# A gated convolution block and a mixture of experts on eight cores: the first loads, the shared expert's first layers, and how expert outputs are stored and summed

## The chip, the cores and the metric

The kernel runs on the 8 cores of one Trainium2 chip. Each core takes 2 of the 16 sequences of 2048 rows and needs nothing from the others. The time is the device time of one execution in microseconds (us), set by the slowest core. The engines are TensorE (PE: matrix products), VectorE (DVE), ScalarE (ACT), GpSimd (POOL) and SyncE (SP, which only issues transfers); 16 DMA engines per core move data.

## What is computed

```python
x = x + layernorm(attn(layernorm(x)))
x = x + layernorm(ffn(layernorm(x)))
# attn: h = rmsnorm(x); decay, gate = sigmoid(h @ Wdecay), sigmoid(h @ Wgate)
#   local = 7-tap causal convolution of h; state = scan(gate * h, decay); mem = h @ Wk @ M.T @ Wmem
#   mixed = x + concat(local, state, mem) @ Wc
#   mixed + silu(rmsnorm(mixed) @ Wg) * (rmsnorm(mixed) @ Wup) @ Wdown
# ffn: scores = sigmoid(x @ gate_W); the best 2 of 8 experts, weights g1, g2 (they sum to 1)
#   expert e: gelu(x @ W1[e] + b1[e]) @ W2[e] + b2[e]
#   out = g1 * y1 + g2 * y2 + gelu(x @ Ws1 + bs1) @ Ws2 + bs2
```

D is 1024, the hidden sizes are 4096 (feed-forward) and 512 (experts).

## The kernel before, in words

A core has 32 tiles of 128 rows (NT), in 8 blocks of 4 tiles (NB, block = 512 rows), 4 blocks a sequence (NF). The program is written out engine by engine (`sync_program`, `gpsimd_program`, `tensor_program`, `vector_program`, `scalar_program`); each engine works strictly in the written order and waits on semaphores, so a wait holds up all that stands behind it on its engine.

*Head and first stage.* SP loads four x tiles (xr), then 16 constants with one semaphore (consts_in), then four more x tiles. POOL issues the weights as casting transfers, WdV and WgV (decay and gate) in two column halves each (L513, L514), then WkV, WmV, M_b, Wc3V, Wc1V, Wc2V and small ones. DVE waits for all 16 constants before its first work (L1056, the identity matrix eye_b), then makes row statistics, and after POOL's powers (block_rstd) the 56 diagonals of the convolution (L1107), which TensorE's first transpose (L720) waits for, since all count on dve_setup. ACT normalizes (hn), TensorE transposes, ACT copies out (hT); then for each of 8 channel groups come the decay and gate products (L773) and the convolution (L783), and at last the output products with Wc1V and Wc2V (L814). *The feed-forward* (L871, L892) streams weights through a ring of 5 buffers; behind it the rows are normalized again (xnr), transposed (xnT), stored as scr_xn and scr_xnT, and the result so far goes to the output y.

*Expert stage.* Routing sorts the rows by expert into 39 jobs of 128 slots a sequence (TJ), 78 in all (NJ). A job n gathers its rows (xg, POOL, L595), transposes them, makes hidden (L971) and output (L995); ACT copies the output into yev[n % 2] (take_y, L1502), and SP stores it at once as rows of scr_y, in slot order (L499). From n = 44 (SUM_AT) on, the sums of the first sequence are made beside the jobs, one tile per two jobs: POOL gathers the two expert rows of each row of the tile from scr_y (load_sum, L665, two transfers of 512 KB), TensorE makes the shared expert's second layer (shared_out, L942 and L944), DVE sums (L1341, L1344) and takes statistics (L1348), POOL makes the scale (sum_scale, L672 to L677), ACT normalizes (applied, L1515), and POOL adds the tile onto y by an accumulating transfer (add_out, L684). The tiles of the second sequence follow behind the last job in the same way, with 5 buffers (yb1L, yb2L).

*The shared expert's first layer* (shared_in, L916, 32 products a block; ACT's gelu into hsT, take_shared L1486) is made for blocks 0 to 3 ahead of the jobs, for blocks 4 to 7 behind them, each ahead of its four tiles, from Ws1L and xsL loaded then.

## Time and profile before

| what | us |
|---|---|
| median of 3 runs (lowest, highest) | 2697.49 (2696.95, 2703.33) |
| the profiled execution's own time | 2712.05 |
| its span, first to last instruction (core 6, the slowest) | 2710.5 |
| spans of the 8 cores | 2678.7 to 2710.5 |
| PE, DVE, ACT, POOL busy in the span | 2493.8, 1069.4, 749.1, 443.2 |

Times in the profile are counted from the span's start. A timeline row gives start, duration, engine, line, operation, tiles (out<-in) and count, and in brackets how long the engine was idle before it and what ended that. "us to landing" of a transfer is from its issue to the semaphore.

### The profile page before, as it was taken

What the parts mean: (1) busy time and instruction counts of PE and PEld (TensorE: products, weight loads), DVE (VectorE), ACT (ScalarE), POOL (GpSimd) and SP (SyncE); (2) the same over time, 40 slices, a digit from 0 to 9 for tenths busy, and PEclk for the clock granted to TensorE, in tenths of its full rate; (3) what the DMA queues carried; (4) which work ended last, traced back from release to release, by engine and by line L of the source; (5) the groups of instructions that cost most, each with busy time, mean ns of one, the idle gap of its engine ahead of it and who ended that gap; (6) DMA issues with size and microseconds to landing.
All of it is one profiled execution on the core that took longest, in us unless ns stands there. A gap on an engine that the chain in (4) does not pass through costs nothing.

```text
span 2710.5 us, 36527 instructions; the slowest of 8 cores (2678.7 to 2710.5 us)
## 1 busy us (share of the span) xinstructions
PE 2493.8 (92%) x12409; PEld 1162.6 (43%) x12650; DVE 1069.4 (39%) x1789; ACT 749.1 (28%) x1181; POOL 443.2 (16%) x724
## 2 busy tenths in 40 slices
PE   1999999999999999999999999999998899998753
PEld 0444444444444444444444444444443455444211
DVE  2766666676221413314133251431413231443243
ACT  1545555554210111201112011020111444444221
POOL 2011111000100201101001010010111122444244
PEclk9999999999999999999999999999999999999876
DMA  9488887614874795887978979785675556889776
GB/s 183 80 123 140 140 141 124 112 65 123 195 193 145 238 238 195 238 204 231 215 215 226 219 222 234 236 251 188 237 271 211 197 178 180 239 243 225 221 178 147
DMA packets 183233, 517.83 MB, mean 191 GB/s; under 512 B 48391, under 2 KB 96135, under 8 KB 154000
## 3 DMA queue, kind: packets, MB, share of 16 engines
q1 hardware_dynamic: 92784, 327.92, 38.2%
q0 software_dynamic: 89984, 185.46, 35.3%
q8 instruction: 110, 1.80, 0.3%
q10 hardware_dynamic: 288, 2.10, 0.2%
q14 instruction: 67, 0.55, 0.1%
HBM read 446.58 MB, written 160.43 MB: 224 GB/s over the span
## 4 chain that ended last, share of the span: by engine, by line
PE 76%; DVE 8%; DMA 6%; issue 4%; POOL 2%; ACT 2%; SPq 1%; DVEq 0%; POOLq 0%; ACTq 0%
PE pp L871 32%; PE pp L892 16%; PE pp L814 6%; PE pp L773 5%; PE pp L971 4%; PE pp L995 4%; PE pp L783 2%; DVE cd L1091 1%; DVE st_f L1098 1%; DMA xg<-scr_xn,TOK 1%; PE pp L720 1%; PE pp L953 1%; PE pp L916 1%; DVE bns L1064 1%; PE pp L944 1%
## 5 line engine op out<-in xcount | busy, mean ns | idle before, releaser
L871 PE MATMUL pp<-h2Tin,ring 128*128 128x512 bf16 x4014 | 909.9, 388 | 10.9 <-DVE h2Tin L1173 3.7
L871 PEld LDWEIGHTS pp<-h2Tin,ring 128*128 128x128 bf16 x4096 | 406.9, 99 | 510.1 <-issue 96.0
L1473 ACT ACTIVATE slu<-pp 128x512 f32<-128x512 f32 x256 | 152.9, 597 | 1064.1 <-PE pp L871 1064.0
L892 PE MATMUL pp<-ring,gT 128*128 128x512 bf16 x2001 | 439.8, 379 | 2.6
L1300 DVE TENSOR_TENSOR gT<-slu,pp 128x512 bf16<-128x512 f32 x256 | 176.1, 688 | 583.0 <-PE pp L871 579.9
L892 PEld LDWEIGHTS pp<-ring,gT 128*128 128x128 bf16 x2048 | 199.8, 98 | 239.7
L1314 DVE TENSOR_TENSOR zb<-zb,pp 128x512 f32<-128x512 f32 x64 | 44.0, 688 | 373.8 <-PE pp L892 373.8
L605 POOL TENSOR_SCALAR rz<-mvz 128x1 f32<-128x1 f32 x32 | 7.1, 221 | 923.3 <-DVE mvz L1148 923.3
L971 PE MATMUL pp<-page,xgT 128*128 x620 | 153.4, 391 | 4.6 <-issue 3.2
L995 PE MATMUL pp<-page,hgT 128*128 x617 | 147.3, 379 | 2.7 <-ACT yev L1502 2.2
L773 PE MATMUL pp<-hT,WdV 128*128 128x512 bf16 x502 | 120.4, 379 | 3.1 <-ACT hT L1391 2.6
L773 PE MATMUL pp<-hT,WgV 128*128 128x512 bf16 x500 | 120.3, 379 | 0.6
L814 PE MATMUL pp<-Wc1V,locT 128*128 128x512 bf16 x497 | 113.8, 379 | 7.5 <-ACT kT L1433 5.8
L1331 DVE COPY xgT<-pp 128x1024 bf16<-128x1024 bf16 x78 | 53.8, 690 | 159.5 <-PE pp L953 159.5
L814 PE MATMUL pp<-Wc2V,stT 128*128 128x512 bf16 x503 | 115.1, 379 | 0.5
L595 POOL DMA_INDIRECT xg<-scr_xn,TOK x78 | 78.4, 1005 | 179.0 <-PE pp L953 160.3
L783 PE MATMUL pp<-hT,diags 128*128 128x512 bf16 x439 | 106.8, 379 | 0.5
L1134 DVE SCALAR_TENSOR_TENSOR xr<-pp,NMRc,xr 128x512 f32<-128x512 f32 x64 | 44.5, 746 | 126.6 <-PE pp L814 125.7
L995 PEld LDWEIGHTS pp<-page,hgT 128*128 128x128 bf16 x624 | 61.2, 98 | 77.3 <-issue 6.4
L971 PEld LDWEIGHTS pp<-page,xgT 128*128 128x128 bf16 x624 | 62.5, 100 | 69.1 <-issue 10.4
L916 PE MATMUL pp<-xsL,Ws1L 128*128 128x512 bf16 x126 | 37.8, 466 | 52.4 <-ACT hsT L1486 44.1
L1502 ACT COPY yev<-pp 128x512 f32<-128x512 f32 x156 | 84.2, 596 | 6.1 <-DMA scr_y<-yev 6.0
(195 smaller groups left out, 2478.6 us busy)
## 6 DMA issues: line engine op xcount, KB each, us to landing
ring<-scr_w SPq DMA_DIRECT2D x192, 1024.0 KB, 8.4
scr_y<-yev SPq DMA_DIRECT2D x78, 512.0 KB, 4.3
xr<-x SPq DMA_DIRECT2D x32, 512.0 KB, 8.9
scr_mix<-xr SPq DMA_DIRECT2D x32, 512.0 KB, 3.1
zb<-scr_mix POOLq DMA_DIRECT2D x32, 512.0 KB, 10.4
xb<-x POOLq DMA_DIRECT2D x32, 512.0 KB, 7.8
scr_e<-W POOLq DMA_DIRECT2D x16, 1024.0 KB, 61.4
y<-zb POOLq DMA_DIRECT2D x32, 512.0 KB, 6.7
```

Of the source, the lines that this page charges most:

```text
L595: pool.indirect_dma_start(out=xg[n % NXG][:], out_offset=None, in_=scr_xn[s], in_offset=bass.IndirectOffsetOnAxis(ap=TOK[s][:, n % TJ:n % ...
L773: i = pe.matmul(bank(b0), wv[:, kc, c * P:(c + 1) * P], hT[:, kc, HP:HP + FT], start=(kc == 0), stop=(kc == DC - 1))
L783: i = pe.matmul(bank(4 + c % 2), diags[:, idx * P:(idx + 1) * P], hT[:, c, HP - s:HP + FT - s], start=(s == 0), stop=(s == 6))
L814: i = pe.matmul(half(pt, hh), lhs, half(rhs, hh), start=(kc == 0), stop=(kc == 17))
L871: i = pe.matmul(bank(2 * (fc % 2) + kind), wv[:, kc, (fc % 4) * P:(fc % 4 + 1) * P], src[:, kc, :], start=(kc == 0), stop=(kc == DC - 1))
L892: i = pe.matmul(bank(4 + tt), gT[:, 8 * q + fc, tt * P:(tt + 1) * P], wv[:, fc, :], start=(q == 0 and fc == 0), stop=(q == 3 and fc == 7))
L916: i = pe.matmul(bank(2 + hc % 2), wv[:, kc, hc * P:(hc + 1) * P], src[:, kc, :], start=(kc == 0), stop=(kc == DC - 1))
L971: i = pe.matmul(bank(1), xgT[n % 2][:, kc, :], page[kc][:, bass.ds(v * H, H)], start=False, stop=(kc == DC - 1))
L995: i = pe.matmul(half(pp[2], hh), hgT[:, hc, :], page[8 + 2 * hc + hh][:, bass.ds(v * FT, FT)], start=(hc == 0), stop=(hc == 3))
L1300: v.tensor_mul(gT[:, fc, :], slu[fc % 2][:], bank(2 * (fc % 2) + 1)).then_inc(ff_ready, 1)
L1473: s.activation(slu[fc % 2][:], bank(2 * (fc % 2)), AF.Silu).then_inc(silu_ready, 1)
L1502: s.copy(half(yev[n % 2], hh), half(pp[2], hh)).then_inc(y_copied, 1)
```

## The change

The constants are split: eye_f and four column constants (cw_c, n1w, bd_c, bg_c) are issued from ACT's queue with semaphores of their own (eye_in, cols_in), the other 12 stay on SP. WdV and WgV are cast in one transfer each, full rows. The second four x tiles wait for WgV. The first transpose waits for eye_b alone, a channel's convolution for its own diagonals. ACT makes a one-column activation ahead of its first normalization.

All eight first layers of the shared expert are made ahead of the jobs, in the order SHARED (blocks 4, 5, 6, 0, 1, 2, 3, 7), from two xs buffers, the last from xnT; the results of blocks 4 to 7 are stored in scr_hs by ACT and loaded back by SP into hsT as its four buffers come free. What was loaded for them behind the jobs (Ws1L, xsL) is gone, and xnT of block 7 is no longer stored.

Expert outputs are scattered by POOL (scatter_y) to row k * 2048 + token of scr_y, by a table DST which routing makes beside TOK; empty slots get an index out of bounds and are skipped. A tile's two expert rows are then one plain load of 1 MB on SP, its residual a plain load from y (xo, one buffer beside the jobs, five behind them), DVE adds it, and SP stores the result. The buffer space at the start of the on-chip memory, which belongs to POOL's transfers (dynamic_dma_scratch_size), goes from 16 KB to 8 KB. The slot tables SL1 and SL2 are gone.

```diff
-SB0 = 16512
+SCRATCH = 8192
+SB0 = SCRATCH + 128
...
+NYP = 3
+NYL = 5
+SHARED = [4, 5, 6, 0, 1, 2, 3, 7]
...
+    nc = bass.Bass("TRN2", target_bir_lowering=False, dynamic_dma_scratch_size=SCRATCH)
...
+    scr_y = [scratch(f"scr_y{s}", [2 * T, D], F32) for s in range(NSEQ)]
+    scr_hs = scratch("scr_hs", [NF, P, 4 * FT], BF16)
...
-            for dst, src in ((eye_f[:], eye_i), (n1w[:], n1w_i), (n2w[:], n2w_i), (bd_c[:], bd_i),
-                             (bg_c[:], bg_i), (cw_c[:], cw_i), (sscol[:], ss_i),
+            for dst, src in ((n2w[:], n2w_i), (sscol[:], ss_i),
                              (mscol[:], ms_i), (rscol[:], rs_i), (bcb[:], bc_i), (wrev[:, 0], wrev_i),
-                             (mask[:], mask_i), (full[:, 0], full_i), (jrow[:, :, 0], jrow_i), (pcol[:], pcol_i), (bs1c[:], bs1_i)):
+                             (mask[:], mask_i), (full[:, 0], full_i), (fullk[:, :, 0], fullk_i), (jrow[:, :, 0], jrow_i), (pcol[:], pcol_i), (bs1c[:], bs1_i)):
                 sp.dma_start(out=dst, in_=src).then_inc(consts_in, 16)
+            w.wait_ge(wz_in[1], 16)
             for tt in range(TPF):
                 load_x(TPF + tt)
 
...
-            def load_xs(b, dst):
-                w.wait_ge(xnT_out, 16 * (b + 1))
-                sp.dma_start(out=dst, in_=scr_xnT[b]).then_inc(xs_in[b % 2], 16)
+            def load_xs(k):
+                if k >= 2:
+                    w.wait_ge(sh1_acc, 4 * (k - 1))
+                w.wait_ge(xnT_out, 16 * (SHARED[k] + 1))
+                sp.dma_start(out=xs[k % 2][:], in_=scr_xnT[SHARED[k]]).then_inc(xs_in[k % 2], 16)
...
+            for k in (2, 3, 4):
+                load_xs(k)
...
-            store_xnT(NB - 1)
+            for k in (5, 6):
+                load_xs(k)
             w.wait_ge(logit_acc, NB)
-            w.wait_ge(xnT_out, 16 * NB)
+            w.wait_ge(sh1_acc, 4 * NB)
             sp.dma_start(out=Ws2V[:], in_=scr_e[17].rearrange("p (c n) -> p c n", c=4)).then_inc(ws2_in, 16)
 
...
-                sp.dma_start(out=scr_y[n // TJ][(n % TJ) * P:(n % TJ + 1) * P, :], in_=yev[n % 2][:]).then_inc(y_st[n % 2], 16)
...
+            def load_sum(i):
+                s, t = i // NTILE, i % NTILE
+                if NYP <= i < NTILE or i >= NTILE + NYL:
+                    k = i - (NYP if s == 0 else NYL)
+                    w.wait_ge(y_stored[k % NYL], 16 * (k // NYL + 1))
+                src = scr_y[s].rearrange("(k t p) d -> t p k d", k=2, p=P)[t]
+                sp.dma_start(out=sum_buf(i)[:], in_=src).then_inc(yp_in[i % NYL], 16)
+
+            def load_residual(i):
+                if i < NTILE:
+                    w.wait_ge(out_ready, i)
+                elif i - NTILE >= NYL:
+                    w.wait_ge(out_ready, i - NYL + 1)
+                sp.dma_start(out=res_buf(i)[:], in_=rows(y_out, i)).then_inc(xo_in[i % NYL], 16)
+
+            def store_out(i):
+                w.wait_ge(out_ready, i + 1)
+                sp.dma_start(out=rows(y_out, i), in_=sum_buf(i)[:, 0]).then_inc(y_stored[i % NYL], 16)
+
+            x1_landed(w)
+            w.wait_ge(tok_ready, 2)
+            y_rows_landed(w, 0)
+            load_sum(0)
+            load_residual(0)
+            load_sum(1)
+            for i in range(NTILE):
+                if i + 2 < NTILE:
+                    load_sum(i + 2)
+                store_out(i)
+                if i + 1 < NTILE:
+                    load_residual(i + 1)
+                if i % TPF == TPF - 1:
+                    j = i // TPF
+                    w.wait_ge(sh2_acc, 2 * (i + 1))
+                    w.wait_ge(hs_out, 16 * NF)
+                    w.wait_ge(hs_in, 16 * j)
+                    sp.dma_start(out=hsT[j][:].rearrange("p c n -> p (c n)"), in_=scr_hs[j]).then_inc(hs_in, 16)
             w.wait_ge(h_acc, NJ)
-            load_xs(5, xsL[1][:])
-            for b in (6, 7):
-                w.wait_ge(sh1_acc, 4 * (b - 1))
-                load_xs(b, xsL[b % 2][:])
+            for i in range(NTILE, NTILE + NYL):
+                load_residual(i)
+            y_rows_landed(w, 1)
+            for i in range(NTILE, NTILE + NYL):
+                load_sum(i)
+            for i in range(NTILE, NT):
+                store_out(i)
+                if i - 1 >= NTILE and i - 1 + NYL < NT:
+                    load_residual(i - 1 + NYL)
+                    load_sum(i - 1 + NYL)
+            for i in range(NYL):
+                w.wait_ge(y_stored[i], 16 * ((NT + NYL - 1 - i) // NYL))
...
-            for h in range(2):
-                cs = slice(h * FT, (h + 1) * FT)
-                pool.dma_start(out=WdV[:, :, cs], in_=kcn(Wdecay[:, cs])).then_inc(wz_in[h], 16)
-                pool.dma_start(out=WgV[:, :, cs], in_=kcn(Wgate[:, cs])).then_inc(wz_in[h], 16)
+            pool.dma_start(out=WdV[:], in_=kcn(Wdecay)).then_inc(wz_in[0], 16)
+            pool.dma_start(out=WgV[:], in_=kcn(Wgate)).then_inc(wz_in[1], 16)
...
-            def load_sum(i):
-                s, t = i // NTILE, i % NTILE
-                y1, y2, landed, _ = sum_bufs(i)
-                last = (s + 1) * TJ
-                for k in range(2):
-                    w.wait_ge(y_st[k], 16 * ((last + 1 - k) // 2))
-                if s == 0:
-                    w.wait_ge(tok_ready, 2)
-                    if i >= 3:
-                        w.wait_ge(y_added[i % 3], 16 * (i // 3))
-                    if i >= 2:
-                        w.wait_ge(sum2_ready, i - 1)
-                else:
-                    w.wait_ge(h_acc, NJ)
-                    if t >= 5:
-                        w.wait_ge(y_addedL[t % 5], 16 * (t // 5))
...
-                for y, SL in ((y1, SL1), (y2, SL2)):
-                    pool.indirect_dma_start(out=y[:], out_offset=None, in_=scr_y[s],
-                                            in_offset=bass.IndirectOffsetOnAxis(ap=SL[s][:, t:t + 1], axis=0)
-                                            ).then_inc(landed, 16)
...
+            top_row = pool.to_reg(2 * T - 1)
+
+            def scatter_y(n):
+
+                w.wait_ge(y_copied, 2 * (n + 1))
+                s = n // TJ
+                pool.indirect_dma_start(
+                    out=scr_y[s], out_offset=bass.IndirectOffsetOnAxis(ap=DST[s][:, n % TJ:n % TJ + 1], axis=0),
+                    in_=yev[n % 2][:], in_offset=None, bounds_check=top_row, oob_is_err=False
+                ).then_inc(y_st[n % 2], 16)
 
...
-                pool.dma_start(out=rows(y_out, i), in_=sum_bufs(i)[0][:], accum_op=ALU.add).then_inc(done, 16)
...
+            for n in range(NJ + 2):
+                if n >= 2:
+                    scatter_y(n - 2)
...
-            w.wait_ge(dve_setup, N_SETUP)
+            w.wait_ge(eye_ready, 1)
...
-                    if F == 0:
-                        w.wait_ge(wz_in[c // 4], 32)
...
+                        w.wait_ge(wz_in[b0 % 2], 16)
...
+                    w.wait_ge(diag_ready, 7 * min(F * DC + c + 1, DC))
...
-            for b in range(NF - 1):
-                shared_in(b, Ws1V, xs[b % 2])
+            for k in range(NB - 2):
+                shared_in(k)
             turn_xn(NB - 1)
-            shared_in(NF - 1, Ws1V, xs[1])
+            shared_in(NB - 2)
             logits(NB - 1)
+            shared_in(NB - 1)
...
-                                    cw_c[:, idx:idx + 1]).then_inc(dve_setup, 1)
+                                    cw_c[:, idx:idx + 1]).then_inc(diag_ready, 1)
...
+                    w.wait_ge(hs_out, 16 * NF * s)
...
+                    own.step(v.tensor_scalar(used[:], tokf[:], 1.0, 4.0 * T, ALU.is_lt, ALU.mult))
+                    own.step(v.tensor_scalar_add(tokf[:], tokf[:], -2.0 * T))
+                    own.sync()
+                    own.step(v.tensor_scalar(late[:], tokf[:], float(T), -float(T), ALU.is_ge, ALU.mult))
+                    own.step(v.tensor_tensor(DST[s][:], used[:], tokf[:], ALU.add))
+                    own.sync()
+                    own.step(v.tensor_add(tokf[:], tokf[:], late[:]))
+                    own.sync()
+                    v.tensor_scalar_max(TOK[s][:], tokf[:], 0.0).then_inc(tok_ready, 1)
...
+                else:
+                    w.wait_ge(normed_ready, i + 1)
+                    w.wait_ge(xo_in[i % NYL], 16 * (i // NYL + 1))
+                    v.tensor_add(y1, y1, res_buf(i)[:]).then_inc(out_ready, 1)
...
-            w.wait_ge(consts_in, 16 * 16)
-            w.wait_ge(dve_setup, 9)
+            s.dma_start(out=eye_f[:], in_=eye_i).then_inc(eye_in, 16)
+            for dst, src in ((cw_c[:], cw_i), (n1w[:], n1w_i), (bd_c[:], bd_i), (bg_c[:], bg_i)):
+                s.dma_start(out=dst, in_=src).then_inc(cols_in, 16)
+            w.wait_ge(dve_setup, N_SETUP)
+            own.step(s.activation(hn[:, 0, 0:1], zerosF[:, 0:1], AF.Identity, scale=zerosF[:, 0:1]))
+            own.sync()
             normed(0)
+            w.wait_ge(cols_in, 16 * 4)
...
+            def take_shared(k):
+                b = SHARED[k]
+                dst = hsT[b % NF] if k < NB - 1 else hsS
+                if NF - 1 <= k < NB - 2:
...
+                if b >= NF:
+                    w.wait_ge(hs_ready, 4 * (k + 1))
+                    w.wait_ge(hs_out, 16 * (b - NF))
+                    s.dma_start(out=scr_hs[b - NF], in_=dst[:].rearrange("p c n -> p (c n)")).then_inc(hs_out, 16)
```

TensorE around the start of the expert stage, before (xs and xnr are normalized rows, xg the gathered ones; L892 is the feed-forward, L720 the transposes of block 7, L833 the router's product):

```order
L892 MATMUL pp<-ring_132,gT 128x512 x32
L916 MATMUL pp<-xs_150,Ws1V 128x512 x32
L916 MATMUL pp<-xs_151,Ws1V 128x512 x32
L916 MATMUL pp<-xs_150,Ws1V 128x512 x32
L720 MATMUL pp<-eye_b,xnr 128x128 x32
L916 MATMUL pp<-xs_151,Ws1V 128x512 x32
L833 MATMUL pp<-gateW_b,xnT 128x8 x32
L953 MATMUL pp<-eye_b,xg_145 128x128 x8
```

And with the change (the lines are shifted: L915, L942, L743, L856 and L981 answer to L892, L916, L720, L833 and L953):

```order
L915 MATMUL pp<-ring_131,gT 128x512 x32
L942 MATMUL pp<-xs_149,Ws1V 128x512 x32
L942 MATMUL pp<-xs_150,Ws1V 128x512 x32
L942 MATMUL pp<-xs_149,Ws1V 128x512 x32
L942 MATMUL pp<-xs_150,Ws1V 128x512 x32
L942 MATMUL pp<-xs_149,Ws1V 128x512 x32
L942 MATMUL pp<-xs_150,Ws1V 128x512 x32
L743 MATMUL pp<-eye_b,xnr 128x128 x32
L942 MATMUL pp<-xs_149,Ws1V 128x512 x32
L856 MATMUL pp<-gateW_b,xnT 128x8 x32
L942 MATMUL pp<-xnT,Ws1V 128x512 x32
L981 MATMUL pp<-eye_b,xg_144 128x128 x8
```

Eight groups of 32 products stand now between the feed-forward and the first gathered rows, for four; the last follows the router's product.

POOL within two jobs of the summed part, before (L595 gathers a job's rows, L665 a tile's expert rows, L684 accumulates into y):

```order
L595 DMA xg_145<-scr_xn,TOK_81 128x1024
L665 DMA yb_2_179<-scr_y,SL_0_90 128x1024
L665 DMA yb_1_181<-scr_y,SL_0_92 128x1024
L684 DMA y<-yb_0_177 128x1024
L595 DMA xg_146<-scr_xn,TOK_81 128x1024
L672 TENSOR_SCALAR ro<-mvo 128x1
L674 TENSOR_TENSOR ro<-ro,neghalf 128x1
L675 TENSOR_SCALAR nmo<-mvo 128x1
L677 TENSOR_TENSOR nmo<-nmo,ro 128x1
L595 DMA xg_147<-scr_xn,TOK_81 128x1024
```

And with the change (L649 gathers a job's rows, L708 scatters a job's outputs):

```order
L708 DMA scr_y<-yev_173,DST_92 4096x1024
L649 DMA xg_144<-scr_xn,TOK_82 128x1024
L708 DMA scr_y<-yev_174,DST_92 4096x1024
L649 DMA xg_145<-scr_xn,TOK_82 128x1024
L716 TENSOR_SCALAR ro<-mvo 128x1
L718 TENSOR_TENSOR ro<-ro,neghalf 128x1
L719 TENSOR_SCALAR nmo<-mvo 128x1
L721 TENSOR_TENSOR nmo<-nmo,ro 128x1
```

Per two jobs two scatters take the place of two gathers and an accumulating store.

SP behind the last job, with the change (before, two issues of xsL stood here): the residuals xoL and sums ypL of five tiles, then a store, a residual and a sum in turn.

```order
L524 DMA xoL_188<-y 128x1024
L524 DMA xoL_189<-y 128x1024
L524 DMA xoL_190<-y 128x1024
L524 DMA xoL_191<-y 128x1024
L524 DMA xoL_192<-y 128x1024
L517 DMA ypL_183<-scr_y 128x2x1024
L517 DMA ypL_184<-scr_y 128x2x1024
L517 DMA ypL_185<-scr_y 128x2x1024
L517 DMA ypL_186<-scr_y 128x2x1024
L517 DMA ypL_187<-scr_y 128x2x1024
L528 DMA y<-ypL_183 128x1024
L528 DMA y<-ypL_184 128x1024
L524 DMA xoL_188<-y 128x1024
L517 DMA ypL_183<-scr_y 128x2x1024
```

## Rows read from the trace of the kernel before

**Rows 1.** The page, parts 4 and 5: the chain by engine; ACT's copies of expert outputs

```profile
PE 76%; DVE 8%; DMA 6%; issue 4%; POOL 2%; ACT 2%; SPq 1%; DVEq 0%; POOLq 0%; ACTq 0%
...
L1502 ACT COPY yev<-pp 128x512 f32<-128x512 f32 x156 | 84.2, 596 | 6.1 <-DMA scr_y<-yev 6.0
```

**Rows 2.** Timeline of the head

```profile
34.09 0.23 DVE L1056 CAST eye_b<-eye_f 128x128 bf16<-128x128 f32 x1 [31.92 <-DMA bs1c<-bs_c]
...
43.83 11.05 DVE L1107 TENSOR_SCALAR diags<-eye_f,cwcol 128x128 bf16<-128x128 f32 x56
...
63.02 1.89 PE L773 MATMUL pp<-hT,WgV 128*128 128x512 bf16 x8
```

**Rows 3.** Windows: us; PE, PEld, DVE, ACT, POOL busy (x); PEclk; DMA share; GB/s

```profile
2070.80:2115.20 44.40, 34.43 (x189) 16.76 (x191) 22.99 (x37) 16.14 (x25) 13.56 (x26) 0.91 0.80 284
...
2321.00:2537.30 216.30, 193.46 (x1108) 93.91 (x1129) 86.66 (x128) 92.91 (x152) 93.99 (x136) 0.96 0.87 226
2537.30:2710.50 173.20, 82.13 (x298) 28.59 (x304) 66.96 (x96) 33.24 (x36) 76.19 (x112) 0.74 0.68 180
```

**Rows 4.** DMA issues of the head: KB each, median us to landing

```profile
xr<-x SPq DMA_DIRECT2D x4, 512.0 KB, 8.3
...
Wc1V<-Wc POOLq DMA_DIRECT2D x1, 2048.0 KB, 74.3
Wc2V<-Wc POOLq DMA_DIRECT2D x1, 2048.0 KB, 85.7
```

**Rows 5.** Tile WgV, its issues and min/median/max to landing

```profile
L514 POOL DMA_DIRECT2D WgV<-Wgate x2: 911/922/932, 2.8 to 4.5; - x2
...
DMA to landing us min/median/max: 27.1/36.7/46.4
```

**Rows 6.** Timeline of PE at the first output products

```profile
116.57 3.61 PE L814 MATMUL pp<-Wc1V,locT 128*128 128x512 bf16 x16 [1.04 <-ACT YV L1442]
```

**Rows 7.** Timeline at the start of the expert stage

```profile
2090.90 8.47 PE L916 MATMUL pp<-xs,Ws1V 128*128 128x512 bf16 x31 [4.71 <-DMA xs<-scr_xnT]
...
2103.78 3.40 PE L720 MATMUL pp<-eye_b,xnr 128*128 128x128 bf16 x32 [4.42 <-DVE xnr L1168]
...
2106.97 7.30 PE L916 MATMUL pp<-xs,Ws1V 128*128 128x512 bf16 x31
```

**Rows 8.** Waits of 2320 to 2540: us in total, times, longest

```profile
DVE yb L1341 <- DMA yb<-scr_y,SL: 67.0, 9, 11.0
...
POOL yb L665 <- DMA y<-yb: 26.1, 6, 7.5
```

**Rows 9.** Waits of 2537 to 2711

```profile
PE pp L916 <- ACT hsT L1486: 44.1, 3, 15.6
```

**Rows 10.** Timeline of DVE in the end, two tiles' first sums

```profile
2567.00 1.41 DVE L1341 SCALAR_TENSOR_TENSOR yb1L<-yb1L,G,pp 128x512 f32<-128x512 f32 x2
...
2571.53 1.41 DVE L1341 SCALAR_TENSOR_TENSOR yb1L<-yb1L,G,pp 128x512 f32<-128x512 f32 x2
```

**Rows 11.** Timeline: DVE's add of two tiles in on-chip memory

```profile
2075.71 1.23 DVE L1155 TENSOR_TENSOR zb<-zb,xb 128x1024 f32<-128x1024 f32 x1 [0.17 <-DVE zb L1151]
```

**Rows 12.** Timeline of POOL in the end

```profile
2547.07 1.06 POOL L665 DMA_INDIRECT yb1L<-scr_y,SL  x1 [16.27 <-DMA scr_y<-yev]
...
2568.64 1.21 POOL L677 TENSOR_TENSOR nmo<-nmo,ro 128x1 f32<-128x1 f32 x1
...
2580.14 0.19 POOL L677 TENSOR_TENSOR nmo<-nmo,ro 128x1 f32<-128x1 f32 x1
```

**Rows 13.** DMA issues of 2200 to 2320

```profile
scr_y<-yev SPq DMA_DIRECT2D x27, 512.0 KB, 3.9
...
yb<-scr_y,SL POOLq DMA_INDIRECT x4, 6.2
```

**Rows 14.** Line L595 in 2130 to 2320: ns min/median/max, first and last start

```profile
L595 POOL DMA_INDIRECT xg<-scr_xn,TOK x43: 945/947/1042, 2131.5 to 2318.3; - x43
```

**Rows 15.** Windows of 10 us in the end

```profile
2550.00:2560.00 10.00, 7.34 (x33) 3.10 (x33) 0.00 (x0) 3.06 (x4) 5.34 (x6) 0.84 0.98 338
```

More of the change, by code:

```diff
@@ L1273, in route @@
                 elif step == 10:
-                    for k in range(2):
-                        own.step(v.tensor_tensor(ont[:, k, :, 0], *spread(
-                            ont[:, k, :, 0], full[:].rearrange("p o t -> p t o")), ALU.mult))
+                    part = ont[:, :, :, 0].rearrange("p k t j -> p (k t) j")
+                    own.step(v.tensor_tensor(part, *spread(part, fullk[:]), ALU.mult))
                 elif step < ROUTE_STEPS:
@@ L1361, in vector_program @@
                     route(1, ROUTE_STEPS)
-                if SUM_AT <= n < SUM_AT + 2 * NTILE:
-                    summed((n - SUM_AT) // 2, (n - SUM_AT) % 2)
+                i, odd = (n - SUM_AT) // 2, (n - SUM_AT) % 2
+                if 0 <= i < NTILE:
+                    summed(i, odd)
+                if 1 <= i <= NTILE and not odd:
+                    summed(i - 1, 2)
             for i in range(NTILE, NT):
```

152 lines of the change are left out of this document (66 added, 86 removed).

## The prediction

> **What bounds the kernel now.** I read the chain of waits first, then the stretches of the program, and then the places where the diff changes something. TensorE holds 76% of the chain [rows 1], nearly all of it in the two middle stages, which the diff leaves alone. So the change can only pay where TensorE waits: the head, the start of the expert stage, and the end. In the head DVE idles 31.9 us for the last of 16 constants, the 56 diagonals it makes then end at 54.9, ahead of the first transpose, and the first gate product comes at 63.0 [rows 2]. The start of the expert stage takes 44.4 us (2070.8 to 2115.2). In the summed part of it (2321 to 2537.3) TensorE is busy 193.5 of 216.3 us with the DMA engines at 0.87; behind the last expert it is busy 82 of 173.2 us [rows 3].
>
> The sum is made against the profiled execution, 2712.05 us (span 2710.5). That is 14.6 above the median of the runs, 2697.49; I carry the difference over to the median. About 0.3% (8 us) is what a measurement of this kernel can tell from no change.
>
> **The head.** The stats no longer wait for the last constant but for four x tiles, which land 8.3 us (median) after issues at 1.1 to 2.5 [rows 4], and for the identity matrix, now from ACT's queue: some 13. From the cast of the identity matrix to the first diagonal takes 9.7 us (34.1 to 43.8), from the last diagonal to the first gate product 8.1 (54.9 to 63.0) [rows 2], and the normalization, hidden beside the diagonals today and bounded by their 11.0, some 5 between them: 36 to 42. The diagonals themselves now lie beside this. Then the weights decide. Today the first half of WgV lands at 2.8+27.1 = 29.9, with as much of WdV, and the second at 4.5+46.4 = 50.9 [rows 5]. A full-row cast of 2 MB takes 12.3 us: Wc2V lands 85.7-74.3 later than Wc1V, plus the 0.9 between their issues [rows 4, 5]. The next x tiles now wait behind WgV, so WgV comes whole at 29.9+12.3 = 42: gain 21. The next user is the first output product at 116.6 [rows 6], which needs Wc2V, the sixth issue behind WgV's second (4.5+6 x 0.9 = 9.9, and 85.7): 95 or 96. No gain above 21.5 can be kept. I take **-20**; ends -22, and -12 if WgV still lands at 51. At nothing I cost the diagonals, which end before WgV lands, and the delayed x tiles: DVE wants them two channels after WgV.
>
> **The start of the expert stage.** Four groups of 32 products move here from the end. 31 of them took 7.3 us [rows 7], so 4 x 7 = 28. They fill the 4.4 us wait for xnr. Against that, two xs buffers now serve seven loads: the third waits 4.7 us today [rows 7], the fifth should wait 2, and the sixth some 5, since SP issues it behind three 1 MB pages, at 338 GB/s [rows 15] 3.1 us each. Copying out hsT is ACT's and SP's and lies beside this. **+31**; ends +24 (no new wait) and +38 (4.7 at each of three more loads).
>
> **The summed part of the expert loop.** The outputs now go out by 78 indirect stores on POOL, in token order; the sums come by plain 1 MB loads on SP, and the accumulate becomes a load, a DVE add and a store. TensorE's idle here is 22.8 us. DVE waits 67.0 us for gathered rows, and POOL holds those gathers back 26.1 us for the accumulating stores before them [rows 8]. Both waits go; what is late next is the residual, of one buffer only, and xg behind the same DMA load, since the bytes hardly fall. DVE's extra add of 1.23 us [rows 11] per two jobs hides behind the shared product. **-14**; ends 0 and -23.
>
> **The end.** Today each block's first layer waits for ACT, which normalizes the four tiles before it: 44.1 us in three waits [rows 9]. This goes with the groups. After it: sum loads may start 9.8 us behind the last expert product (2547.1) [rows 12], 2.3 later with a scatter (gathers of 512 KB land after 6.2, the plain stores after 3.9 [rows 13]): 12. The first load lands in 6. DVE's period is 4.5 us a tile (2567.0, 2571.5) and gains an add of 1.23 [rows 10, 11], 0.1 between: 5.9 x 16 = 94. The last tile's POOL, ACT, DVE and store add 8. With 3 for unevenness: 123, for 173.2. DMA moves 2 MB a tile, 31 MB after five residuals loaded early; at 338 GB/s, reached by plain gathers here [rows 15], 92 us, just beside DVE's 94. At the summed part's rate, 226/0.87 = 260 GB/s [rows 3], it is 119, an end of 139. **-50**; ends -34 and -55.
>
> **Sum**: -20+31-14-50 = -53: 2659 for the profiled execution, **2644** for the median.
>
> **Rivals** (times for the median).
> *A. DMA bounds both last parts.* Bytes per tile hardly change: summed part 0, end -34: -20+31+0-34 = -23, 2674. For it: 0.87 busy [rows 3] leaves little. Against: the waits there are for queued gathers behind accumulating stores [rows 8], and plain transfers run at 338 GB/s [rows 15].
> *B. The scatter holds yev (slower).* ACT may copy outputs n only when scatter n-2 has landed. Copying is 2 x 0.6 us [rows 1], POOL's turn 0.3. A pair of jobs before the sums takes 8.9 (43 gathers from 2131.5 to 2318.3, 4.45 apart [rows 14]), so the landing may take 8.9-1.5 = 7.4. The nearest rows are 6.2 (gather) and 3.9 (store) [rows 13]. Beyond 7.4 each us costs one a pair, some 20 pairs; with 9.8 before the sums that is 2.4 x 20 = 48, and with 12.5 in them, where a pair takes 216.3/17 = 12.7, 1.3 x 17 = 22: -53+70 = +17, 2714.
> *C. DVE holds POOL up.* A POOL product of 0.19 us takes 1.21 where it starts beside one of DVE's sums [rows 12], and the scatters are issued on POOL. With 2.7 of such holds a scatter lands after 8.9: 1.5 over, x 20 pairs = 30: -23, 2674. Against: 43 xg gathers, each issued beside a DVE copy, took 0.95 us at the median and 1.04 at most [rows 14].
> By the Trainium skill (SBUF — State Buffer, "A bandwidth-pool intuition that's wrong"), a DMA from GpSimd's software path of some 620 ns takes some 3100 beside a DVE copy, since descriptors wait for the shared port. That rule speaks against moving 78 stores from SP to POOL, and would make 2674 of 2644. The trace agrees for POOL's own product (1.21 for 0.19), not for its gathers.
> *D. Half the descriptor space.* SCRATCH falls from 16 KB to 8. If POOL's 13 casts no longer fit, it stops until WdV has landed (30), the statistics' power comes at 30 for 19, the first product at 46 for 42, and the five casts of a block may hold it again: +4 to +15, 2653. No row shows such a stop.
>
> **Chances.** Forecast 0.68, A 0.13, B 0.07, C 0.07, D 0.05. The likeliest case alone spans -22+24-23-55 = -76 to -12+38+0-34 = -8, so 2621 to 2689; the extremes of all four terms together are unlikely, and A, C and D lie inside. I give 2621 to 2686. Faster by over 0.3%: 0.87 (a part of A and the upper end of the forecast fall short); same 0.06; slower 0.07.
>
> **What would show it.** First gate product near 42 and first output product near 96. First transpose of gathered rows near 2126 (2115.2-20+31). In the summed part fewer than 12 us of TensorE idle, and no wait of ACT yev on the scatter; scatter landings under 7.4 us before the sums. From the last expert product to the end 123 us, DVE busy near 90 of them. Wrong would make it: WgV at 50; scatter landings over 8 us; DVE's period over 7 us at the end, waiting for yp or xo.

## The result, and the profile after

The changed kernel takes 0.9859 of the time of the kernel before, 95% interval 0.9836 to 0.9883: 38 us less, at 2659. The forecast was 2644, 53 us less. So the sign and the range held, and over a quarter of the gain was missing. The profiled execution took 2659.12 us (span 2657.6, core 6). In the profile of before, cores 4 to 7 were granted 0.98 of the clock in the feed-forward, for 1.00 on cores 0 to 3, and are 25 us longer there, so lengths of stages are compared by the median over cores 0 to 3 alone. A stage ends at the first or last matrix product of its kind:

| stage (us), ends at | before | after | difference | forecast |
|---|---|---|---|---|
| head: first gate product | 63.0 | 48.5 | -14.5 | -20 |
| first output product | 54.0 | 54.1 | +0.1 | 0 |
| first stage: first feed-forward product | 577.4 | 581.7 | +4.3 | 0 |
| feed-forward: last product | 1349.2 | 1348.7 | -0.5 | 0 |
| start of the expert stage: first transpose of gathered rows | 44.5 | 79.6 | +35.1 | +31 |
| jobs before the sums: first shared output product | 207.2 | 204.2 | -3.0 | 0 |
| summed part: last expert product | 212.0 | 204.4 | -7.6 | -14 |
| end | 175.9 | 124.3 | -51.6 | -50 |

The differences add up to -37.7, the time that was measured. The -3.0 of the jobs before the sums is no wait that went: TensorE's busy time fell from 201.5 to 197.8 us, at a granted clock of 0.99 for 0.98, and its idle time rose from 5.9 to 6.9. The chain of waits by engine, beside [rows 1]:

```profile
PE 80%; DMA 6%; issue 6%; DVE 4%; ACT 1%; POOL 1%; SPq 1%; DVEq 0%; another core or an unknown queue 0%; POOLq 0%; ACTq 0%
```

DVE's share of the chain fell from 8% to 4%. The head's timeline on core 6 (start, duration, line, operation; in brackets the idle time before it and what ended it), and last the landings of WdV and WgV, beside [rows 2, 5]:

```profile
9.95 0.64 POOL L577 DMA_DIRECT2D prow<-prow_i  x1
31.22 0.54 POOL L578 DMA_DIRECT2D b1z<-b1z  x1 [20.63 <-issue]
32.40 0.24 POOL L605 TENSOR_SCALAR ve<-mv 128x4 f32<-128x4 f32 x1
...
35.84 4.64 ACT L1428 ACTIVATE hn<-xr,NMSc,S1c 128x1024 bf16<-128x1024 f32 x4 [30.11 <-DVE NMSc L1108]
46.77 2.50 PE L795 MATMUL pp<-hT,WdV 128*128 128x512 bf16 x8 [2.58 <-ACT hT L1437]
49.06 3.01 PE L795 MATMUL pp<-hT,WgV 128*128 128x512 bf16 x8
...
WdV<-Wdecay POOLq DMA_DIRECT2D x1, 2048.0 KB, 29.3
WgV<-Wgate POOLq DMA_DIRECT2D x1, 2048.0 KB, 42.1
```

The x statistics end on DVE at 16.5. POOL, whose next work is their power, waits for nothing that the profile shows, stands 20.6 us before its twelfth load and begins the power at 32.4. The first WdV product comes at 46.8, not where the weights would allow it. WgV had landed at 2.8+42.1 = 44.9, WdV at 1.6+29.3 = 30.9: POOL goes on 0.3 us after WdV has landed, and on each of the other seven cores 0.3 or 0.4 us after it. The first output product then came at 103.73, for 116.57 before [rows 6] and 95 or 96 forecast.

The start of the expert stage on core 6, beside [rows 7]; first what SP issues there, then TensorE:

```profile
2043.29 20.92 SPq L465 DMA_DIRECT2D xs<-scr_xnT  x3
2074.77 2.46 SPq L459 DMA_DIRECT2D page<-scr_e  x3
2077.34 1.06 SPq L465 DMA_DIRECT2D xs<-scr_xnT  x2
...
2059.76 17.91 PE L942 MATMUL pp<-xs,Ws1V 128*128 128x512 bf16 x80
2090.35 9.79 PE L942 MATMUL pp<-xs,Ws1V 128*128 128x512 bf16 x32 [12.68 <-DMA xs<-scr_xnT]
...
2101.98 6.85 PE L942 MATMUL pp<-xs,Ws1V 128*128 128x512 bf16 x31
```

Windows of the jobs before the sums, the summed part and the end (us; PE, PEld, DVE, ACT, POOL busy; granted clock; DMA share; GB/s), beside [rows 3], and waits in the summed part, beside [rows 8]:

```profile
2116.70:2325.80 209.10, 199.88 (x1321) 107.03 (x1342) 52.90 (x101) 99.11 (x180) 89.41 (x88) 0.98 0.53 169
2325.80:2533.40 207.60, 188.09 (x1108) 91.50 (x1129) 105.89 (x144) 92.62 (x152) 91.48 (x128) 0.99 0.86 267
2533.40:2657.60 124.20, 67.58 (x175) 16.73 (x176) 85.21 (x112) 22.69 (x20) 34.57 (x65) 0.62 0.80 270
```

```profile
DVE yp L1377 <- DMA yp<-scr_y: 15.3, 3, 6.1
...
DVE yp L1392 <- DMA xo<-y: 13.6, 7, 4.1
...
ACT yev L1562 <- DMA scr_y<-yev,DST: 9.1, 7, 3.4
```

DVE's 67 us of waits for gathered rows are down to 15.3, but 13.6 for the one residual buffer are new, and TensorE still idles 207.6-188.1 = 19.5 us on core 6, for 22.8 before and fewer than 12 forecast. Core 6 is no typical core here: the median over cores 0 to 3 is 20.1 before and 13.5 after, 6.6 of the 7.6 us that the stage got shorter. ACT waits 9.1 us for the scatter, where the forecast had no such wait. The DMA engines stay at 0.86.

The end, DVE's timeline (beside [rows 10, 11]), and last TensorE's wait at the ninth tile:

```profile
2549.17 1.41 DVE L1377 SCALAR_TENSOR_TENSOR ypL<-ypL,G,pp 128x512 f32<-128x512 f32 x2 [21.22 <-DMA ypL<-scr_y]
...
2601.98 0.75 DVE L1377 SCALAR_TENSOR_TENSOR ypL<-ypL,G,pp 128x512 f32<-128x512 f32 x1 [6.59 <-PE pp L972]
...
2609.34 1.40 DVE L1377 SCALAR_TENSOR_TENSOR ypL<-ypL,G,pp 128x512 f32<-128x512 f32 x2
...
2615.00 1.40 DVE L1377 SCALAR_TENSOR_TENSOR ypL<-ypL,G,pp 128x512 f32<-128x512 f32 x2
...
2644.45 1.40 DVE L1377 SCALAR_TENSOR_TENSOR ypL<-ypL,G,pp 128x512 f32<-128x512 f32 x2
...
2653.20 1.23 DVE L1392 TENSOR_TENSOR ypL<-ypL,xoL 128x1024 f32<-128x1024 f32 x1 [3.01 <-ACT ypL L1575]
...
2599.47 0.58 PE L970 MATMUL pp<-b2s,GT 9*128 9x512 bf16 x1 [18.06 <-ACT GT L1553]
```

The first sum starts 15.8 us after the last expert product (2533.4), the sixteenth 95.3 later at 2644.45, and 13.1 follow: 124.2. A tile takes 5.66 (2609.34 to 2615.00). At the ninth tile DVE stands 6.6 us and then 1.6 more for TensorE, which itself had waited for the second half of the transposed gates (GT).

### The profile page after: what moved, and what is told of

Read it like the earlier page. It is cut to its first block, busy times and chain, and to the rows that moved or that the text cites. A ratio compares the mean times of both kernels' runs of the same rounds, so it can differ in the third digit from the quotient of the medians.

```text
span 2657.6 us, 36648 instructions; the slowest of 8 cores (2639.3 to 2657.6 us)
## 1 busy us (share of the span) xinstructions
PE 2480.3 (93%) x12410; PEld 1153.2 (43%) x12650; DVE 1107.7 (42%) x1825; ACT 749.8 (28%) x1182; POOL 439.2 (17%) x704
## 4 chain that ended last, share of the span: by engine, by line
PE 80%; DMA 6%; issue 6%; DVE 4%; ACT 1%; POOL 1%; SPq 1%; DVEq 0%; another core or an unknown queue 0%; POOLq 0%; ACTq 0%
PE pp L894 32%; PE pp L915 17%; PE pp L837 8%; PE pp L795 7%; PE pp L999 4%; PE pp L1023 3%; PE pp L806 3%; DMA y<-yp 1%; PE pp L743 1%; DMA scr_y<-yev,DST 1%; PE pp L972 1%; PE pp L981 1%; SPq L416 1%; DMA xo<-y 1%; PE pp L814 1%
## 5 line engine op out<-in xcount | busy, mean ns | idle before, releaser
L894 PE MATMUL pp<-h2Tin,ring 128*128 128x512 bf16 x4014 | 883.4, 380 | 10.6 <-DVE h2Tin L1203 3.7
L894 PEld LDWEIGHTS pp<-h2Tin,ring 128*128 128x128 bf16 x4096 | 400.0, 98 | 490.3 <-issue 9.9
L915 PE MATMUL pp<-ring,gT 128*128 128x512 bf16 x2001 | 439.8, 379 | 2.6
L915 PEld LDWEIGHTS pp<-ring,gT 128*128 128x128 bf16 x2048 | 199.4, 98 | 240.2
L1023 PE MATMUL pp<-page,hgT 128*128 x617 | 148.9, 383 | 11.0 <-ACT yev L1562 10.6
L1367 DVE COPY xgT<-pp 128x1024 bf16<-128x1024 bf16 x78 | 53.8, 690 | 158.4 <-PE pp L981 158.3
L708 POOL DMA_INDIRECT scr_y<-yev,DST x78 | 87.7, 1124 | 193.8 <-ACT yev L1562 174.1
L1023 PEld LDWEIGHTS pp<-page,hgT 128*128 128x128 bf16 x624 | 61.4, 98 | 87.1 <-issue 18.4
L649 POOL DMA_INDIRECT xg<-scr_xn,TOK x78 | 78.3, 1003 | 71.1 <-PE pp L981 47.3
```

What stands on the lines that cost most here:

```text
L649: pool.indirect_dma_start(out=xg[n % NXG][:], out_offset=None, in_=scr_xn[s], in_offset=bass.IndirectOffsetOnAxis(ap=TOK[s][:, n % TJ:n % ...
L708: pool.indirect_dma_start(out=scr_y[s], out_offset=bass.IndirectOffsetOnAxis(ap=DST[s][:, n % TJ:n % TJ + 1], axis=0), in_=yev[n % 2][:], ...
L894: i = pe.matmul(bank(2 * (fc % 2) + kind), wv[:, kc, (fc % 4) * P:(fc % 4 + 1) * P], src[:, kc, :], start=(kc == 0), stop=(kc == DC - 1))
L915: i = pe.matmul(bank(4 + tt), gT[:, 8 * q + fc, tt * P:(tt + 1) * P], wv[:, fc, :], start=(q == 0 and fc == 0), stop=(q == 3 and fc == 7))
L1023: i = pe.matmul(half(pp[2], hh), hgT[:, hc, :], page[8 + 2 * hc + hh][:, bass.ds(v * FT, FT)], start=(hc == 0), stop=(hc == 3))
```

## The experiments

Lengths of stages in us, median over cores 0 to 3 of each kernel's profiled execution, and the ratio to the kernel before from timed runs:

| run | head | to output | first stage | start | jobs | summed | end | ratio (95%) |
|---|---|---|---|---|---|---|---|---|
| before | 63.0 | 54.0 | 577.4 | 44.5 | 207.2 | 212.0 | 175.9 | 1 |
| b_ring8 | 75.2 | 53.9 | 583.7 | 43.2 | 207.6 | 212.0 | 174.3 | 1.0035 (1.0017, 1.0053) |
| b_head | 44.9 | 55.4 | 576.8 | 43.4 | 207.7 | 212.6 | 175.6 | 0.9909 (0.9883, 0.9935) |
| after | 48.5 | 54.1 | 581.7 | 79.6 | 204.2 | 204.4 | 124.3 | 0.9859 (0.9836, 0.9883) |
| a_ring10 | 44.0 | 55.5 | 583.9 | 80.8 | 205.5 | 206.7 | 123.6 | 0.9861 (0.9831, 0.9892) |
| a_accum | 48.8 | 53.8 | 582.0 | 79.7 | 208.2 | 201.5 | 123.2 | 0.9870 (0.9845, 0.9895) |
| a_nores | 49.0 | 54.1 | 581.6 | 82.2 | 203.9 | 192.2 | 117.4 | 0.9778 (0.9739, 0.9816) |
| a_noadd | 47.9 | 54.5 | 583.7 | 80.9 | 207.0 | 208.3 | 118.3 | 0.9838 (0.9800, 0.9877) |
| a_gather | 48.5 | 54.1 | 582.9 | 81.0 | 204.5 | 216.9 | 133.6 | 0.9946 (0.9924, 0.9968) |
| a_acc14x | 43.5 | 56.0 | 576.3 | 68.7 | 207.4 | 203.5 | 124.1 | 0.9808 (0.9752, 0.9865) |
| a_y3 | 44.0 | 56.1 | 585.3 | 69.7 | 203.0 | 205.2 | 122.6 | 0.9783 (0.9738, 0.9828) |
| a_gt | 44.4 | 55.2 | 576.3 | 68.4 | 205.3 | 204.7 | 124.5 | 0.9780 (0.9722, 0.9837) |
| a_small | 44.8 | 55.8 | 584.0 | 68.3 | 203.8 | 204.8 | 123.8 | 0.9815 (0.9775, 0.9855) |

My theory after reading the two traces: the smaller buffer space of POOL's transfers (descriptor space from here on) cost some 8 us in head and first stage, the place of two loads in SP's queue 7 to 12 us at the start, and bytes hold the summed part. The rival for each is in the expectations. The differences of single executions in one stage are good to 2 or 3 us (feed-forward and unchanged stages vary by so much in the table).

**b_ring8: the descriptor space alone, in the kernel before.**

```diff
-    nc = bass.Bass("TRN2", target_bir_lowering=False)
+    nc = bass.Bass("TRN2", target_bir_lowering=False, dynamic_dma_scratch_size=8192)
```

> The kernel before with 8 KB of descriptor space instead of 16 KB and nothing else. Theory R (the space fills): POOL's casts at the start now stop after 10 or 11 of them until the first weights have landed, and the five casts of each block in the first stage hold POOL's small products for the next block; the trace should show POOL idle some 10 to 30 us at a cast in the head and one or two holds of 20 us and more in the first stage, with TensorE waiting for ACT hn or h2 there. It should cost +4 to +10 us in all (0.15 to 0.4%), +3 to +6 of them from the first combination to the feed-forward. Rival N (the space is no bound; the changed kernel lost its 4 us in the first stage to something else): within 1 us of the kernel before, no hold of POOL at a cast.

It cost 0.35%, 9 us (5 to 14), by the timed runs; in the profile the head is 12.2 longer and the first stage 6.3, more than the timed runs say. POOL's timeline of core 1, and TensorE's wait for ACT in the first stage, last in the kernel before:

```profile
29.92 0.89 POOL L520 DMA_DIRECT2D Wc2V<-Wc  x1 [20.46 <-issue]
51.66 0.53 POOL L524 DMA_DIRECT2D b1z<-b1z  x1 [18.88 <-issue]
276.47 0.83 POOL L531 DMA_DIRECT2D scr_w<-Wup  x1 [29.95 <-issue]
374.85 0.83 POOL L531 DMA_DIRECT2D scr_w<-Wg  x1 [49.00 <-issue]
...
PE pp L720 <- ACT hn L1382: 7.3, 5, 5.7
...
PE pp L720 <- ACT hn L1382: 2.1, 5, 0.6
```

Nothing but the space differs, and POOL, which was never held at a cast before, stops four times for 19 to 49 us (and once more later, for 21). All eight cores show these stops, and none does with 16 KB. TensorE waits 7.3 us for ACT hn in the first stage, for 2.1 before. Theory R holds. The Trainium skill ("DMA: Bandwidth & Descriptors", Terms) says that GpSimd's software path writes its descriptors to rings in SBUF; this run agrees, since halving that space alone stops its issuer.

**a_ring10: the changed kernel with 10 KB.**

```diff
-SCRATCH = 8192
+SCRATCH = 10240
```

> The changed kernel with 10 KB of descriptor space instead of 8. Theory R: a quarter more room lets 13 casts of the head through (it stopped at the twelfth), so the statistics' power no longer waits, the first gate product comes at 45 to 46 instead of 49, and the holds in the first stage become fewer: ratio to the kernel before 0.983 to 0.985 against 0.986, that is 2 to 7 us less than the changed kernel. If the holds come from wrapping round and not from the size, the head gains and the first stage doesn't: 2 to 4 us less. Rival N: nothing changes, first gate product at 49.

The head gained 4.5 us, somewhat more than expected (44.0). The first stage didn't gain (583.9): POOL was still held 48.6 us at one cast and 38.0 at another (core 1). The timed ratio can't tell it from the changed kernel.

**b_head: the head alone, with 16 KB.** The edits of the change to the two weight casts, the constants, the x tiles, diag_ready and ACT's early activation, put into the kernel before.

> The kernel before with the changed head alone: full-row weight casts, constants split over two queues, the next four x tiles behind WgV, 16 KB of descriptor space kept. The forecast gave -20 us for the head, first gate product at 42 rather than 63. Theory R (the descriptor space took part of it back): first gate product at 44 to 46, gain 17 to 20 us at that point and all of it kept to the feed-forward, ratio 0.993 (0.9925 to 0.9940). Rival W (the weights decide alone, WgV lands at 45 whatever the space): first gate product near 47 to 49, as in the changed kernel, gain 14 to 16, ratio 0.9945.

```profile
34.18 2.40 PE L770 MATMUL pp<-hT,WdV 128*128 128x512 bf16 x8 [2.58 <-ACT hT L1391]
45.81 3.48 PE L770 MATMUL pp<-hT,WgV 128*128 128x512 bf16 x8 [9.24 <-DMA WgV<-Wgate]
```

On core 3 the first product comes at 34.2 rather than 46.8, and then WgV is waited for. The head gains 18.1 us, the stages to the feed-forward keep 17.3 of them; the timed ratio says 25 (18 to 32). So the forecast's head was right within 2 us but for the descriptor space, whose price in the changed kernel is 48.5-44.9 = 3.6 in the head (1.3 of them made up by the first output product) and 4 to 6 in the first stage. The weights set 45 in this kernel, not 42.

**a_accum: the plain sums undone.**

```diff
-                store_out(i)
-                if i + 1 < NTILE:
-                    load_residual(i + 1)
...
+                pool.dma_start(out=rows(y_out, i), in_=sum_buf(i)[:, 0], accum_op=ALU.add).then_inc(y_stored[i % NYL], 16)
...
-                if 1 <= i <= NTILE and not odd:
-                    summed(i - 1, 2)
```

`summed(i, 2)` is DVE's add of the residual; the same goes behind the last job.

> The changed kernel with the plain sums undone: POOL adds the normalized tile to the output rows by an accumulating store, as before, and there is no residual load, no add on DVE and no plain store. Theory D (DMA and the residual hold the last two parts): the bytes are the same, but DVE's waits for the one residual buffer go (12 us of them in the summed part) and DVE's period at the end falls by 1.2 us x 16; POOL's accumulating stores run beside the scatters. It gives the summed part 0 to -5 and the end -5 to -15: ratio 0.981 to 0.985. Rival P (plain sums are what gains, since accumulating stores are slow and queue on POOL before the scatters and gathers): summed part +5 to +14, ratio 0.988 to 0.995.

Neither theory: ratio 0.9870, the summed part 3 us shorter, the end 1, the jobs before the sums 4 longer, all about what single profiles can tell. Whether the residual comes by an accumulating store on POOL or by a load, an add on DVE and a store makes no difference here. The profile counts fewer bytes with the accumulating stores (235 GB/s in the summed part for 270), but the DMA engines are as busy (0.90 for 0.88).

**a_nores and a_noadd: bytes against DVE's time.** The first drops the residual loads and adds y2 in their place; the second keeps them and adds two columns.

```diff
-                    w.wait_ge(xo_in[i % NYL], 16 * (i // NYL + 1))
-                    v.tensor_add(y1, y1, res_buf(i)[:]).then_inc(out_ready, 1)
+                    v.tensor_add(y1, y1, y2).then_inc(out_ready, 1)
```

The code above is the first run's; its residual loads are taken out too. In the second:

```diff
-                    v.tensor_add(y1, y1, res_buf(i)[:]).then_inc(out_ready, 1)
+                    v.tensor_add(y1[:, 0:2], y1[:, 0:2], res_buf(i)[:, 0:2]).then_inc(out_ready, 1)
```

> The changed kernel without the residual loads: DVE adds the second routed output to the normalized tile in their place, so all of DVE's work stays and 0.5 of the 2 MB a tile goes (this kernel leaves the residual out). Theory D (DMA bounds the summed part and the end): the summed part falls from 205 to 190 to 197 us, where TensorE alone is the bound, and the end from 124 to 100 to 110: ratio to the kernel before 0.972 to 0.980. Theory V (DVE's own period and its chain with TensorE and ACT bound the end): end 120 to 124, summed part 200 to 205: ratio 0.983 to 0.986.

> The changed kernel with the residual loads kept but DVE's add cut to two of 1024 columns (the residual is left out of the rest). Theory D: no change, end 122 to 124, summed part 203 to 205: ratio 0.985 to 0.987. Theory V: the end falls by up to 16 x 1.2 = 19 us, to 105 to 112, summed part the same: ratio 0.979 to 0.982.

Windows of the summed part and the end of a_nores on core 7:

```profile
2326.90:2527.70 200.80, 190.25 (x1129) 92.02 (x1129) 105.29 (x144) 92.12 (x152) 91.95 (x128) 0.98 0.78 236
2527.70:2644.70 117.00, 63.11 (x178) 16.13 (x176) 83.94 (x112) 22.69 (x20) 33.51 (x65) 0.65 0.61 216
```

With a quarter of a tile's sum bytes gone the summed part is 12.2 us shorter, and TensorE idles 4.4 instead of 13.5 (medians; 10.6 on core 7). On core 7 DVE waits once for a load of sums, 5.0 us. With DVE's add gone and the bytes kept the part is 3.9 longer. a_nores also takes away DVE's wait for the one residual buffer, which would be a rival; but a_accum takes that wait away too, keeps the DMA engines busy (0.90, for 0.79 in a_nores) and stays at 201.5, for 192.2. So the DMA engines' work bounds the summed part, as theory D says. At the end both runs take only 6 to 7 us off 124, against 14 to 24 (D, for a_nores) and 12 to 19 (V, for a_noadd) expected: neither theory has it alone. That the two limits lie beside each other is the reading that fits both; 29 us of start and tail (15.8 and 13.1) belong to neither period.

**a_gather: the scatter undone too.** On top of a_accum, plain stores of the outputs on SP, and the rows of a tile gathered by POOL as before. The edit of the loads:

```diff
-                src = scr_y[s].rearrange("(k t p) d -> t p k d", k=2, p=P)[t]
-                sp.dma_start(out=sum_buf(i)[:], in_=src).then_inc(yp_in[i % NYL], 16)
...
+                for k, SL in ((0, SL1), (1, SL2)):
+                    pool.indirect_dma_start(out=sum_buf(i)[:, k], out_offset=None, in_=scr_y[s],
+                                            in_offset=bass.IndirectOffsetOnAxis(ap=SL[s][:, t:t + 1], axis=0)
+                                            ).then_inc(yp_in[i % NYL], 16)
```

> The changed kernel with the data path of the kernel before behind the experts: plain stores of the outputs, POOL gathers of the two rows of each token, accumulating stores. Head, shared first layers and descriptor space stay as changed. Against the run with accumulating stores alone it tells what scattering is worth. Theory G (gathers queued on POOL behind the accumulating stores are what held the summed part; plain loads cure it): summed part 212 us for 204, end 130 to 140 for 123, ratio 0.990 to 0.996. Rival H (the order of the first layers gives the whole gain at the end, the summed part is bound by bytes): summed part 204 to 206, end 122 to 126, ratio 0.986 to 0.988.

Waits of the summed part on core 0:

```profile
POOL yp L675 <- DMA y<-yp: 60.9, 11, 7.1
...
DVE yp L1362 <- DMA yp<-scr_y,SL: 54.3, 8, 9.3
```

Against a_accum the summed part is 15.4 us longer and the end 10.4: theory G. Both waits of [rows 8] are back. Scatter and plain loads together are worth about 20 us of the time (0.9946 to 0.9870); which of the two pays wasn't told apart. Against b_head the run also tells what the order of the first layers is worth alone: start +37.6, end -42.0, summed part +4.3, jobs before it -3.2. In sum that is -3, nothing within the error. (Worked out between the profiles of two kernels that also differ in the descriptor space; it wasn't run by itself.)

**a_acc14x: descriptor space and the order of SP's queue.** a_accum without the residual's buffer, SCRATCH 14336, and:

```diff
-            for k in (2, 3, 4):
+            for k in range(2, NB - 1):
                 load_xs(k)
...
             for i in range(13, 16):
                 load_page(i)
-            for k in (5, 6):
-                load_xs(k)
```

> The changed kernel with three things at once that act in different stages: accumulating stores (which free the residual's buffer), 14 KB of descriptor space in the room that this gives, and the sixth and seventh load of shared activations ahead of the last three expert pages. Theory R (descriptor space): first gate product at 44 to 45 for 48.5, first stage 577 to 579 us for 582 to 584. Theory X (order of SP's queue): the start of the expert stage 73 to 76 us for 80, since of the waits of 6 to 13 us for two or three loads only 2 to 4 each stay. Together 10 to 15 us: ratio 0.980 to 0.983. If 14 KB is still too little the first stage stays at 582; if the loads are slow because of the DMA engines' load and not their place in the queue, the start stays at 79 to 80.

Both held, and the start fell by 11 us, more than the 4 to 7 expected. Core 6's products at the start:

```profile
2052.57 16.83 PE L925 MATMUL pp<-xs,Ws1V 128*128 128x512 bf16 x64 [6.04 <-DMA xs<-scr_xnT]
2069.72 14.10 PE L925 MATMUL pp<-xs,Ws1V 128*128 128x512 bf16 x64 [0.32 <-DMA xs<-scr_xnT]
```

The wait of 12.68 us is gone and the start takes 68.7 for 79.6. The first stage is back at 576.3: core 2 waits 0.4 us for ACT hn there, for 3.9 in the changed kernel, though POOL is still held once, for 36.8 us.

**a_y3, a_gt, a_small: three more places.** a_y3 takes 10 KB and gives the room to a third output buffer (ACT waits for scatter n-3); a_gt is a_acc14x with both gate tables transposed before the end's first product; a_small is the changed kernel, its plain sums and 8 KB kept, with the reordered loads, and the small loads tri, prow, b1z and b2s behind block_rstd(0) and halo(0).

```diff
-                if n >= 2:
-                    w.wait_ge(y_st[n % 2], 16 * (n // 2))
+                if n >= 3:
+                    w.wait_ge(y_st[n % 3], 16 * (n // 3))
```

> The run with accumulating stores and the reordered loads of shared activations, with 10 KB of descriptor space (not 14) and the room used for a third output buffer, so that ACT waits for scatter n-3 and not n-2. Rival B of the prediction (the scatter holds the outputs) would show here: if the landing of scatters bounds the expert loop, the summed part falls from 204 to 196 to 199 us and the jobs before the sums by 1 to 4; ratio 0.977 to 0.980. If the bytes bound it, as the run without residual loads says, ACT's waits for the scatter go but TensorE's waits move to the gathered rows or the sums, and the summed part stays at 203 to 206: the ratio is the 0.981 of the run with 14 KB, worse by 5 us for the smaller descriptor space (0.981 to 0.984).

> The run with accumulating stores, 14 KB of descriptor space and reordered loads, and in addition both transposed gate tables of the last stage ahead of its first product (a second table in a dead page), so that the ninth tile doesn't wait for a transpose and a copy. In the changed kernel's trace DVE stood 6.6 + 1.6 us at that place, the rest of the time it worked at its period. If DVE's chain bounds the end: end 115 to 118 us for 124, ratio 0.977 to 0.979. If DMA bounds it: end 122 to 124, the wait reappears at the sum loads.

> The changed kernel with 8 KB of descriptor space and plain sums kept; the four small loads that POOL issues after the weights (two of which it stopped for) now stand behind the first block's statistics, and the reordered loads of shared activations. Theory R: POOL's first stop falls behind its first small products, first gate product at 44 to 45 for 48.5; the first stage keeps its 582; start of the expert stage 68 for 80: 15 to 17 us less than the changed kernel, ratio 0.979 to 0.981. If the first gate product still comes at 48, POOL's statistics weren't what it waited for.

In a_y3 ACT's wait for the scatter falls from 14.1 us to 1.0 on core 2, and the summed part stays (205.2 for 203.5). Its ratio, 0.9783, lies where rival B had it, but the summed part, where the gain had to come from, doesn't; the jobs before the sums are 4.4 shorter than in a_acc14x, yet ACT had waited only 2.7 us for scatters there (core 2), and that length varies from 203 to 208 between the runs of the table. The first row is a_acc14x, the second a_y3, where another wait has come up:

```profile
ACT yev L1536 <- DMA scr_y<-yev,DST: 14.1, 8, 3.3
```

```profile
PE pp L964 <- DVE xgT L1350: 12.2, 4, 5.5
```

In a_gt TensorE's wait for GT in the end is gone and the end stays at 124.5: DVE's waits for the sum loads there rose from 38.4 us to 46.6 (core 2):

```profile
DVE ypL L1361 <- DMA ypL<-scr_y: 46.6, 8, 24.6
```

a_small has its first gate product at 44.8, with POOL's power at 18.4 (core 0) and the first stage still at 584.0. All four are faster than the changed kernel by their stages (head 4, start 11, in two of them first stage 5); their ratios, 0.978 to 0.982, can't be told from each other, and only a_y3's interval stays clear of the changed kernel's by itself.

## Why the prediction was right or wrong

It said faster (0.87), and faster it was, inside the range; the sum was 15 us too far down. What the change would take away in each stage went as forecast; three terms were too favourable (head, start, summed part), and a fourth, the descriptor space, was left out of the sum. By its own terms:

- **The head, -20: -14.5.** Two things. "Then the weights decide" was right, but WgV landed at 44.9, not 42: of the two casts the second came 14.0 us after the first (30.9 and 44.9), for the 12.3 taken from two later casts. That is 3 us, and b_head shows a gain of 18.1. The rest, 3.6, is rival D. The path of the statistics, 36 to 42, was taken to end before the weights land; with POOL held its product came at 46.8 (core 6).
- **Rival D, 0.05: it happened.** Its price of 4 to 15 was right (3.6 and 4.3 in the table), and so was its mechanism in the head: POOL held until WdV landed (forecast 30, came at 30.9), the first product at 46 (came at 46.8). In the first stage "the five casts of a block may hold it again" was right as well. What was wrong was its chance. "No row shows such a stop" is no evidence when the trace was taken with twice the space; it should have been a term of the sum. b_ring8 prices it in the kernel before at 9 us by the timed runs.
- **The start, +31: +35.1.** Four groups of 32 products cost the 28 forecast: TensorE's busy time there rose from 34.7 us to 62.2. Its idle time rose from 9.9 to 17.8, where the forecast had 3 more. The waits were mis-sized: "the fifth should wait 2, and the sixth some 5". On core 6 two loads made TensorE wait 17.8 us, the third 5.1 and the sixth 12.7. It stood behind three pages that themselves waited for the last normalized rows and were issued only at 2074.8; I had counted the pages' transfer and not their wait. a_acc14x takes 10.9 us back, and a_small, with the changed kernel's space and sums, 11.3: it is the order of the loads.
- **The summed part, -14: -7.6.** The two waits of [rows 8] went as forecast and return in a_gather. But "both waits go" was turned into TensorE's idle going, and what is left is held as rival A says, by the DMA engines (0.86 busy, -12.2 us without the residual loads), though A's 0 for this part didn't come either. The step that failed is the evidence against A. The 338 GB/s of [rows 15] came from 10 us of the end, with the engines at 0.98 and DVE idle, and stood for no rate of a whole stage; over the summed part the engines moved 267 GB/s at 0.86.
- **The end, -50: -51.6.** Start 15.8 for 18; sixteen periods of 5.66 make 90.6 for 94; 7.5 behind them (13.1 less the last period) for 8; and 10.4 lost between the tiles, 8.2 of them the unforeseen hold at the ninth, where the sum had 3 for unevenness. So the number is nearer than its terms: two that came out shorter covered one that was missed. A's 139 didn't come. That DVE's 94 and the transfers' 92 lie "just beside" each other is what a_nores, a_noadd and a_gt point to: taking one off leaves the other.
- **Rival B, the scatter holds yev: no.** Scatters took 3.5 us to land before the sums (core 2, median), far below 7.4, and ACT waited for one once (3.7 us, core 6). In the sums it waited 9.1 us (core 6) and 14.1 in a_acc14x, where the third buffer removed the wait for no gain in the summed part.
- **Rival C, DVE holds POOL up: no.** 38 scatter issues of 2150 to 2320 took, in ns min/median/max:

```profile
L708 POOL DMA_INDIRECT scr_y<-yev,DST x38: 1014/1014/1924, 2152.9 to 2318.8; - x38
...
L721 POOL TENSOR_TENSOR nmo<-nmo,ro x32: 189/190/1225, 2335.0 to 2651.4; 128x1 f32<-128x1 f32 x32
```

  POOL's own small product still takes 1225 ns for 189 at worst, a scatter's issue 1924 for 1014. The Trainium skill's rule ("SBUF — State Buffer", "A bandwidth-pool intuition that's wrong") of some 3100 ns for 620 isn't seen on these issues, which show a hold of at most 0.9 us. DVE's copies beside them (xgT<-pp) read TensorE's results, so no run here tests a scatter beside a copy between two tiles of on-chip memory.
